# A graph attention kernel: places outside a visit's node block get an index beyond the table, and the gathers leave those rows out

## The chip, the cores and the metric

One core of one Trainium2 chip. The kernel is written by hand in Bass: every engine has its own instruction stream, and streams meet through semaphores only. The metric is the device time of one execution in microseconds (us); fewer is better. Engines: PE (TensorE), DVE (VectorE), ACT (ScalarE), POOL (GpSimd) and SP (SyncE), which here issues DMAs only.

## What is computed

A graph of 6250 nodes and 200,000 edges, sorted by destination (`dst`), goes through three layers of graph attention; a linear-attention block and a layer of 8 experts follow. The change concerns the graph layers:

```python
xh = (h @ W).reshape(n, heads, d)
a_s = (xh * att_src).sum(-1)
a_d = (xh * att_dst).sum(-1)
alpha = jax.nn.leaky_relu(a_s[src] + a_d[dst], NEG_SLOPE)
amax = jax.ops.segment_max(alpha, dst, num_segments=n)
e = jnp.exp(alpha - amax[dst])
z = jax.ops.segment_sum(e, dst, num_segments=n)
alpha = e / (z[dst] + 1e-16)
out = jax.ops.segment_sum(xh[src] * alpha[:, :, None], dst, num_segments=n)
```

For each edge the row of its source node (256 features and 4 scores, 260 f32, 1040 bytes) is needed, weighed, and added into its destination's row.

## The kernel before

Nodes lie in 49 blocks of 128, edges in 782 tiles of 256 (two halves of 128, one edge on each partition). Since edges are sorted by destination, a tile belongs to one block, or, where a border between two blocks cuts it, to two. The kernel walks through (tile, block) pairs, called visits: 782 + 48 = 830 of them, in 83 windows of 10. A visit handles the edges of its tile that lie in its block. A cut tile is visited twice, and each time the edges of the other block have no effect, because their place in the one-hot matrix `OH` (destination within the block against the partition's number) is all zero. The last tile is filled up with padding edges of destination -1, which lie in no block.

**The walk** (`prepare_walk`, once) works out the visits. On POOL it gathers, by indices, the destination, the next destination and the source of every place (`Dg`, `Ng`, `Sg`); DVE turns them to f32 (`Df`, `Nf`, `Sf`, L328 to L330), subtracts the block's first node (`rel`, L333), marks where a destination ends (`last`, L334), and writes bf16 copies and masks. PE turns `Sf`, `rel` and `last` so that edges lie on partitions (L389), when `rows_ready` has counted all of them; the result is `srcT`, `relT`, `lastT`.

**An edge stage** (`edge_phase`, one for each layer) runs these streams over the 83 windows:

- ACT makes a window's indices as int32 (`make_index`, L1090), five windows ahead.
- POOL gathers (L1079): for each window 20 indirect DMAs of 128 rows each from the table `rows` in HBM (6272 rows) into `G`, a ring of four windows. Ahead of every fourth one `wait_apart` waits until the window four before has been summed, and increments a semaphore.
- DVE adds the scores (`sum_scores`, L1418, the first reader of what was gathered), finds the greatest score of each destination by scans, builds `OH` (L1511), weighs the rows in place (L1519), and adds PE's sums into `acc` (L1537).
- PE multiplies `OH` with the weighed rows (L1273), and turns and spreads small tiles for DVE.
- SP loads masks and one-hot rows; the linear-attention block's tiles run in between on all engines.

Between the stages, `node_phase` makes the next layer's table. After the third follow the router (`final_phase`, which scatters rows to the experts' slots with indirect DMAs, L1942) and the experts (which add their results with accumulating indirect DMAs, L2360). At the start of an edge stage DVE clears its small buffers (L1382 to L1390) and then enters the loop with `turn_onehots` (L1400). `G` is not cleared before: every place of it is written by a gather before it is read.

Of the kernel before, what the change touches and what calls it, by code (L numbers as in the profile page):

```python
# [17 lines left out]
ALU = mybir.AluOpType  # L18
# [3 lines left out]
P = 128  # L22
# [5 lines left out]
NPAD = NB * P  # L28
# [11 lines left out]
GC = -(-NG // P)  # L40
TC = -(-(TG + 1) // P)
BIG = float(2.0 ** 120)
SLOPE = 0.2
LN_EPS = 1e-5
RING = 4
EX = 8
# [32 lines left out]
def wait_apart(eng, sem, value, passed):  # L79

    eng.wait_ge(sem, value)
    eng.sem_inc(passed, 1)  # L85
# [33 lines left out]
def prepare_walk(nc, src, dst, st, dr):  # L119
# [6 lines left out]
    with Phase(nc, "walk") as ph:  # L126
# [21 lines left out]
        Sg = ph.sb("Sg", [P, GC, 2, P], I32)  # L148
        Df = ph.sb("Df", [P, GC, 2, P])
        Nf = ph.sb("Nf", [P, GC, 2, P])  # L150
        Sf = ph.sb("Sf", [P, GC, 2, P])
        rel = ph.sb("rel", [P, GC, 2, P])
        relb = ph.sb("relb", [P, GC, 2, P], BF16)
        last = ph.sb("last", [P, GC, 2, P])
        lanes = ph.sb("lanes", [P, GC, 2, 3, P], BF16)
# [17 lines left out]
        rows_ready = ph.sem("rows_ready")  # L173
# [114 lines left out]
        def _(v):  # L288
            ch = Chain(v, dve)
# [37 lines left out]
            v.wait_ge(src_rows, 16 * GC)  # L327
            ch.add(v.tensor_copy(Df[:, :, :, :], Dg[:, :, :, :]))  # L328
            ch.add(v.tensor_copy(Nf[:, :, :, :], Ng[:, :, :, :]))
            v.tensor_copy(Sf[:, :, :, :], Sg[:, :, :, :]).then_inc(rows_ready, 1)  # L330
            ch.wait()
            for c in range(GC):
                v.tensor_scalar(rel[:, c, :, :], Df[:, c, :, :], blk[:, c:c + 1], None, ALU.subtract).then_inc(rows_ready, 1)  # L333
            v.tensor_tensor(last[:, :, :, :], Df[:, :, :, :], Nf[:, :, :, :], ALU.not_equal).then_inc(rows_ready, 1)  # L334
            for c in range(GC):
                v.tensor_scalar(relb[:, c, :, :], Df[:, c, :, :], blk[:, c:c + 1], None, ALU.subtract).then_inc(rel_ready, 1)
# [21 lines left out]
            for c in range(GC):  # L358
                n = min(P, NG - c * P)
# [80 lines left out]
def node_phase(nc, layer, st, io, dr):  # L440
# [8 lines left out]
    with Phase(nc, f"node{layer}") as ph:  # L449
# [105 lines left out]
        def _(g):  # L555
            g.memset(att[:, :, :], 0.0).then_inc(att_clear, 1)
            g.memset(eps[:, :], LN_EPS).then_inc(consts, 1)
            if first:
# [19 lines left out]
        def _(v):  # L578
# [13 lines left out]
            if not first:  # L592
# [3 lines left out]
                c0.link(v.tensor_scalar(zr[:, :, :], sums, 0.5, 1.0, ALU.is_ge, ALU.subtract))  # L596
                c0.add(v.scalar_tensor_tensor(out=lr[:, :, :], in0=tu[:, :, :], scalar=SLOPE, in1=tu[:, :, :],
                                              op0=ALU.mult, op1=ALU.max))
# [180 lines left out]
def edge_phase(nc, layer, st, io, dr):  # L779
# [11 lines left out]
    CHUNKS = WG // 2  # L791
    KEPT = 3 * H
    with Phase(nc, f"edges{layer}") as ph:
        G = [ph.sb(f"G{r}", [P, WS, GW]) for r in range(RING)]
        index = [ph.sb(f"index{r}", [P, WS], I32) for r in range(RING)]
# [38 lines left out]

        cleared = ph.sem("cleared")
        index_ready = ph.sem("index_ready")
        gathered = [ph.sem(f"gathered{r}") for r in range(RING)]
        masks_in = [ph.sem(f"masks_in{r}") for r in range(RING)]
        rels_in = ph.sem("rels_in")
# [94 lines left out]
        def over_windows(eng, step, ahead, early, mixes=True):  # L934

            rounds = (NW - ahead) // RING

            def unrolled(a, z):
                for w in range(a, z):
                    step(w // RING, w % RING, mixes)  # L940

            def looped(a, z, mix):
                with eng.Fori(a, z) as i:
                    for n in range(RING):
                        step(i, n, mix)

            if mixes:
                unrolled(-early, RING * FILLED)
                looped(FILLED, FULL, True)
                unrolled(RING * FULL, RING * DRAINED)  # L950
                looped(DRAINED, rounds, False)
            else:
                unrolled(-early, RING)
                looped(1, rounds, False)
            unrolled(RING * rounds, NW)
# [113 lines left out]
        @block.gpsimd  # L1069
        def _(g):  # L1070
            def step(i, n, mix):
                w = RING * i + n
                g.wait_ge(index_ready, w + 1)
                for k in range(CHUNKS):
                    if not isinstance(i, int) or i > 0:

                        wait_apart(g, summed, WG * (w - RING) + 2 * k + 2, passed_pool)
                    for s in range(4 * k, 4 * k + 4):
                        g.indirect_dma_start(G[n][:, s, 0:RW], None, dr["rows"],  # L1079
                                             bass.IndirectOffsetOnAxis(index[n][:, s:s + 1], 0)).then_inc(gathered[n], 16)  # L1080

            over_windows(g, step, 0, 0, False)

# [283 lines left out]

        @block.vector
        def _(v):
            if layer == 0:  # L1370
                v.memset(blank[:, :], 0.0).then_inc(blank_set, 1)
                v.wait_ge(blank_set, 1)
                v.tensor_scalar(blank[:, C:C + 1], lane[:, 0:1], float(NPAD), None, ALU.add).then_inc(blank_set, 1)
# [4 lines left out]
            else:  # L1378
                if layer == 2:
                    v.memset(one[:, :], 1.0).then_inc(ones_set, 1)  # L1380
                v.memset(eps[:, :], LN_EPS).then_inc(eps_set, 1)
            v.memset(masks[:, :, :], 0.0).then_inc(cleared, 1)  # L1382
# [5 lines left out]
            v.memset(left[:, :], 0.0).then_inc(cleared, 1)  # L1388
            v.memset(right[:, :], 0.0).then_inc(cleared, 1)
            v.tensor_copy(ps_iota, iota[:, :]).then_inc(cleared, 1)  # L1390
            v.wait_ge(cleared, 2 + RING + 5)
            if layer == 2:
                v.wait_ge(rows_in, 48)

# [25 lines left out]
            def leak(i, n):  # L1420
                w = RING * i + n
                v.wait_ge(tu_ready, w + 1)
                v.scalar_tensor_tensor(out=alpha[n][:, :, 0:WS], in0=tu[:, :, :], scalar=SLOPE, in1=tu[:, :, :],
                                       op0=ALU.mult, op1=ALU.max).then_inc(alpha_ready, 1)
# [350 lines left out]
def final_phase(nc, st, io, dr, ff):  # L1775
# [12 lines left out]
    with Phase(nc, "final") as ph:  # L1788
# [133 lines left out]
        def _(g):  # L1922
            g.memset(eps[:, :], LN_EPS).then_inc(consts, 1)
            g.memset(eps2[:, :], LN_EPS * LN_EPS).then_inc(consts, 1)
            g.memset(upper[:, :], 1.0).then_inc(shapes, 1)
# [22 lines left out]
        def _(v):  # L1948
# [5 lines left out]
            c0.link(v.tensor_scalar(zr[:, :, :], sums, 0.5, 1.0, ALU.is_ge, ALU.subtract))  # L1954
            c0.add(v.scalar_tensor_tensor(out=lr[:, :, :], in0=tu[:, :, :], scalar=SLOPE, in1=tu[:, :, :],
                                          op0=ALU.mult, op1=ALU.max))
# [220 lines left out]
        def _(a):  # L2177
# [11 lines left out]
            def std2(b):  # L2189

                slot = b % TILE_RING
                a.wait_ge(stats2_ready, b + 1)
                a.activation(sd2[:, slot, :], mv2[:, slot, 1:2], ACT.Sqrt, bias=eps2[:, :], scale=1.0 + LN_EPS).then_inc(sd2_ready, 1)

# [330 lines left out]
def build(nc, io, out):  # L2525
# [12 lines left out]
    with ExitStack() as ctx:  # L2538
# [4 lines left out]
        with ExitStack() as inner:  # L2543
            def sbi(name, shape, dt=F32):
                return inner.enter_context(nc.sbuf_tensor(name, shape, dt))

            st["srcT"] = sbi("srcT", [P, NG, 2])
            for n in ("relT", "lastT"):
                st[n] = sbi(n, [P, NG, 2], BF16)
            st["words"] = sbi("words", [P, NW], I32)  # L2550
            prepare_walk(nc, io["src"], io["dst"], st, dr)

            st["acc"] = sbi("acc", [P, NB, GW])
            st["AD"] = sbi("AD", [P, NB, H])
            st["terms"] = sbi("terms", [P, NB, H, 3], BF16)
            st["own"] = sbi("own", [P, NB, H])
            with ExitStack() as mx:
                for n, shape in (("WT", [P, 2, 3 * C]), ("W1T", [P, 2, C]), ("W2T", [P, 2, C]), ("KV", [P, 2, KW]),
                                 ("columns", [P, 3, 2])):
                    st[n] = mx.enter_context(nc.sbuf_tensor(n, shape, F32))  # L2560
                turn_weights(nc, st, io)
                node_phase(nc, 0, st, io, dr)
                for layer in range(3):
                    edge_phase(nc, layer, st, io, dr)
                    if layer < 2:
                        node_phase(nc, layer + 1, st, io, dr)
            ff = {"W1": sbi("W1", [P, EX, 2, FH]), "W2": sbi("W2", [P, EX, HC, C]), "b1": sbi("b1", [P, EX, FH]),
                  "gamma": sbi("gamma", [P, 2]), "beta": sbi("beta", [P, 2]),
                  "ownerF": sbi("ownerF", [P, NT]), "owner": sbi("owner", [P, NT], I32), "place": sbi("place", [P, NT], I32)}
            final_phase(nc, st, io, dr, ff)  # L2570
            experts(nc, st["ident"], io, ff, dr, out)
# [24 lines left out]
```

## Time and profile before

| | us |
|---|---|
| median of 3 runs (7948.16 to 7955.39) | 7954.11 |
| the profiled execution | 7955.8 |
| its span in the profile | 7953.9 |
| the three gather stages (first gather to last) | 2087.3, 2086.5, 2090.2 |

The span is what the profiler sees from the first to the last instruction; the execution's own time has 1.9 us around it. In the rows below, times are us unless marked ns. A group of instructions reads: line, engine, operation, output<-inputs, count, busy time, mean duration of one, idle time of the engine just before them, and what ended that idle time ("issue" means nothing that the profile shows). POOL's busy time for a DMA is the time in which its descriptors are made, not the time in which the data moves.

### The profile page before, as it was taken

To read this page: it belongs to the slowest core of one execution; us is meant where nothing else is said; L and a number is where in the kernel's file an instruction comes from. 1 tells how busy PE (TensorE), PEld (TensorE's weight loads), DVE (VectorE), ACT (ScalarE), POOL (GpSimd) and SP (SyncE) were. 2 spreads that over 40 slices of the span, in tenths; PEclk is the share of its full clock that TensorE was granted. 3 is DMA by queue.
4 is the path that set the end of the run, shared out by engine and by line. 5 is a ranking of instruction groups with operands and counts; after the bars stand their busy time and mean duration, and the time that the engine had idled before them with its cause. 6 is when DMAs were issued, how large, how long until landed. Compare 5 with 4: busy or idle time off the path is not lost. (4 is left out here: it accounts for less than half of the span.)

```text
span 7953.9 us, 126156 instructions
## 1 busy us (share of the span) xinstructions
PE 4797.8 (60%) x21725; PEld 3533.1 (44%) x21726; DVE 5554.6 (70%) x14915; ACT 1766.7 (22%) x6047; POOL 5232.2 (66%) x5533
## 2 busy tenths in 40 slices
PE   3366666656566466666666655576666655542697
PEld 2244444444443344444444433355555544432455
DVE  4477777777778577777777777677777777778343
ACT  1211111111102122222211113133333311114233
POOL 3677777777753777777777744777777777723332
PEclk6788888877775688888877775788888877765899
DMA  3555555555543455555544434555554444436233
GB/s 111 153 168 168 168 168 168 164 160 160 161 119 98 139 145 145 143 144 146 144 138 135 135 91 129 143 145 146 146 146 146 140 136 135 135 116 194 62 55 79
DMA packets 541213, 1098.87 MB, mean 138 GB/s; under 512 B 136235, under 2 KB 333026, under 8 KB 540534
## 3 DMA queue, kind: packets, MB, share of 16 engines
q0 software_dynamic: 274368, 731.65, 33.5%
q1 hardware_dynamic: 265190, 361.56, 14.7%
q14 instruction: 443, 3.63, 0.1%
q8 instruction: 60, 0.98, 0.1%
q10 hardware_dynamic: 1152, 1.05, 0.0%
HBM read 953.92 MB, written 148.64 MB: 139 GB/s over the span
## 5 line engine op out<-in xcount | busy, mean ns | idle before, releaser
L1079 POOL DMA_INDIRECT edges_G<-rows,edges_index x4980 | 4746.7, 953 | 1548.0 <-issue 1482.5
L1273 PE MATMUL edges_ps_o<-edges_G,edges_OH 128*128 128x264 f32 x9960 | 3237.0, 478 | 2236.1 <-DVE acc L1537 2171.1
L1273 PEld LDWEIGHTS edges_ps_o<-edges_G,edges_OH 128*128 128x128 f32 x9960 | 2227.3, 237 | 2953.7 <-DVE acc L1537 2275.8
L1519 DVE TENSOR_TENSOR edges_G<-edges_G,edges_ps_c 128x1024 f32<-128x1024 f32 x1245 | 1502.9, 1207 | 0.0
L1537 DVE TENSOR_TENSOR acc<-acc,edges_ps_o 128x264 f32 x2490 | 1052.3, 423 | 251.8 <-DVE acc L1537 134.5
L1418 DVE TENSOR_TENSOR edges_tu<-edges_ad,edges_G 128x80 f32<-128x80 f32 x249 | 74.9, 301 | 1251.2 <-DMA edges_G<-rows,edges_index 1251.2
L1511 DVE TENSOR_TENSOR edges_OH<-edges_ps_c,relT 128x512 f32<-128x512 f32 x1245 | 847.4, 681 | 10.3 <-issue 2.6
L1098 ACT ACTIVATE edges_node<-terms 128x12 bf16 x2490 | 487.1, 209 | 118.0 <-issue 58.0
L1116 ACT ACTIVATE edges_fade<-edges_ps_s 128x4 f32<-128x4 f32 x249 | 43.3, 174 | 2075.1 <-PE edges_ps_s L1240 2043.1
L1106 ACT ACTIVATE edges_ps_c<-edges_diff 128x80 f32<-128x80 f32 x249 | 60.0, 241 | 1794.6 <-DVE edges_diff L1499 1793.5
L2360 POOL DMA_INDIRECT x<-experts_Y,experts_token x105 | 162.1, 1544 | 374.4 <-issue 220.2
L1405 DVE TENSOR_SCALAR edges_OHT<-edges_rels,lane 128x1280 bf16<-128x1280 bf16 x498 | 270.6, 585 | 0.0
L766 PE MATMUL node_psB<-node_Wx,node_hT 128*128 128x264 f32 x588 | 249.1, 570 | 0.0
L1942 POOL DMA_INDIRECT xslot<-final_XH,final_slots x98 | 104.8, 1069 | 210.0 <-DVE final_slots L2128 181.9
L566 POOL DMA_DIRECT2D rows<-node_ext x147 | 80.4, 547 | 245.2 <-DVE node_Hn L676 125.7
L1231 PE MATMUL edges_ps_s<-edges_node,edges_OHT 128*128 128x12 bf16 x4980 | 161.7, 168 | 127.3 <-DVE edges_OHT L1405 100.7
L2383 PE MATMUL experts_psH<-W,experts_xs 128*128 x420 | 211.2, 626 | 42.5 <-issue 42.3
L1231 PEld LDWEIGHTS edges_ps_s<-edges_node,edges_OHT 128*128 128x128 bf16 x4980 | 161.2, 96 | 167.8 <-issue 87.7
L2480 DVE TENSOR_TENSOR experts_hid<-experts_psH,b 128x512 f32<-128x512 f32 x105 | 72.6, 692 | 226.0 <-PE experts_psH L2383 226.0
L2398 PE MATMUL experts_psY<-W,experts_hT 128*128 x840 | 199.4, 380 | 0.9 <-DVE experts_hT L2487 0.9
L1260 PEld LDWEIGHTS edges_ps_s<-edges_dropped,edges_front 128*128 128x128 f32 x498 | 155.6, 313 | 49.9 <-issue 3.5
L757 PE MATMUL node_psA<-ident,node_Hn 128*128 128x128 f32 x294 | 90.6, 406 | 141.1 <-DVE node_Hn L676 93.5
(336 smaller groups left out, 6350.8 us busy)
## 6 DMA issues: line engine op xcount, KB each, us to landing
edges_rels<-rel SPq DMA_DIRECT2D x249, 640.0 KB
edges_G<-rows,edges_index POOLq DMA_INDIRECT x4980
xslot<-edges_blank SPq DMA_DIRECT2D x80, 650.0 KB
edges_links<-links SPq DMA_DIRECT2D x1992, 0.1 KB
rows<-node_ext POOLq DMA_DIRECT2D x147, 130.0 KB, 2.5
edges_masks<-lanes SPq DMA_DIRECT2D x996, 15.0 KB
experts_X<-xslot SPq DMA_DIRECT2D x105, 130.0 KB, 2.1
node_rows<-rows SPq DMA_DIRECT2D x98, 130.0 KB, 2.1
```

The costliest lines, as they stand in the source:

```text
L766: mm = pe.matmul(psB[slot % 2][:, 0:RW + H], hT[:, slot % TILE_RING, k, :], Wx[:, k, :], start=(k == 0), stop=(k == 1))
L1079: g.indirect_dma_start(G[n][:, s, 0:RW], None, dr["rows"], bass.IndirectOffsetOnAxis(index[n][:, s:s + 1], 0)).then_inc(gathered[n], 16)
L1098: ins = a.activation(node[n][:, g, :], terms[:, bass.ds(b, 1), :, :].rearrange("p a h k -> p (a h k)"), ACT.Copy)
L1231: mm = pe.matmul(ps_ad[:, s * KEPT:(s + 1) * KEPT], OHT[:, s, :], node[n][:, s // 2, :], start=True, stop=True)
L1273: mm = pe.matmul(ps_o[BANK_OF[g]][:, 0:GW], OH[:, 2 * g + j, :], G[n][:, 2 * g + j, :], start=(j == 0), stop=(j == 1))
L1405: v.tensor_scalar(OHT[:, s, :].rearrange("p s e -> p (s e)"), rels[:, c * WG * P:(c + 1) * WG * P], lane[:, 0:1], None, ALU.is_equal).then ...
L1511: v.tensor_tensor(OH[:, 4 * k:4 * k + 4, :], ps_iota.unsqueeze(1).broadcast_to([P, 4, P]), rel.unsqueeze(2).broadcast_to([P, 4, P]), ALU.i ...
L1519: v.tensor_tensor(g4[:, :, :, 0:D], g4[:, :, :, 0:D], ps_w[:, 4 * k:4 * k + 4, :].unsqueeze(3).broadcast_to([P, 4, H, D]), ALU.mult).then_ ...
L1537: v.tensor_tensor(a, a, ps_o[BANK_OF[g]][:, 0:GW], ALU.add).then_inc(added, 1)
L2360: g.indirect_dma_start(dr["x2"], bass.IndirectOffsetOnAxis(token[:, slot, :], 0), Y[:, slot, :], None, compute_op=ALU.add).then_inc(y_out, 16)
L2383: mm = pe.matmul(psH[slot % 2][:, :], xs[:, slot % 2, k, :], W1[:, bass.ds(e, 1), k, :].rearrange("p a f -> p (a f)"), start=(k == 0), sto ...
L2398: mm = pe.matmul(psY[slot % 2][:, 0:C], hT[:, slot % 2, c * P:(c + 1) * P], W2[:, bass.ds(e, 1), c, :].rearrange("p a o -> p (a o)"), star ...
```

## The change

In the walk, after `rel`, two tiles `off` are made: 16384 where `rel` is below 0, and 16384 where it is above 127; both are added to `Sf`, so that a place outside its visit's block asks for a row beyond the table. The gathers get a bound, 6271, and leave out a row whose index is above it. The bound reaches the instruction in a register that is written ahead of each gather. A row left out keeps what was in `G`; so that this is never undefined, DVE clears all four windows of `G` at the start of each edge stage, the first window ahead of all else, and POOL's gathers of the first four windows wait for it (`blanked`).

```diff
+NOWHERE = 16384.0
+assert NOWHERE >= NPAD
...
+        off = ph.sb("off", [P, 2, GC, 2, P])
...
             ch.add(v.tensor_copy(Nf[:, :, :, :], Ng[:, :, :, :]))
-            v.tensor_copy(Sf[:, :, :, :], Sg[:, :, :, :]).then_inc(rows_ready, 1)
+            ch.add(v.tensor_copy(Sf[:, :, :, :], Sg[:, :, :, :]))
             ch.wait()
             for c in range(GC):
                 v.tensor_scalar(rel[:, c, :, :], Df[:, c, :, :], blk[:, c:c + 1], None, ALU.subtract).then_inc(rows_ready, 1)
+            v.wait_ge(rows_ready, GC)
+
+            for k, (edge, beyond) in enumerate(((-0.5, ALU.is_lt), (P - 0.5, ALU.is_gt))):
+                ch.add(v.tensor_scalar(off[:, k, :, :, :], rel[:, :, :, :], edge, NOWHERE, beyond, ALU.mult))
+            ch.wait()
+            ch.link(v.tensor_tensor(Sf[:, :, :, :], Sf[:, :, :, :], off[:, 0, :, :, :], ALU.add))
+            v.tensor_tensor(Sf[:, :, :, :], Sf[:, :, :, :], off[:, 1, :, :, :], ALU.add).then_inc(rows_ready, 1)
             v.tensor_tensor(last[:, :, :, :], Df[:, :, :, :], Nf[:, :, :, :], ALU.not_equal).then_inc(rows_ready, 1)
...
+        blanked = ph.sem("blanked")
...
                         wait_apart(g, summed, WG * (w - RING) + 2 * k + 2, passed_pool)
+                    else:
+                        g.wait_ge(blanked, CHUNKS * n + k + 1)
                     for s in range(4 * k, 4 * k + 4):
                         g.indirect_dma_start(G[n][:, s, 0:RW], None, dr["rows"],
-                                             bass.IndirectOffsetOnAxis(index[n][:, s:s + 1], 0)).then_inc(gathered[n], 16)
+                                             bass.IndirectOffsetOnAxis(index[n][:, s:s + 1], 0),
+                                             bounds_check=NPAD - 1, oob_is_err=False).then_inc(gathered[n], 16)
...
+            def blank_rows(n):
+                for k in range(CHUNKS):
+                    v.memset(G[n][:, 4 * k:4 * k + 4, :], 0.0).then_inc(blanked, 1)
+
+            blank_rows(0)
             if layer == 0:
                 v.memset(blank[:, :], 0.0).then_inc(blank_set, 1)
...
             v.tensor_copy(ps_iota, iota[:, :]).then_inc(cleared, 1)
+            for n in range(1, RING):
+                blank_rows(n)
             v.wait_ge(cleared, 2 + RING + 5)
+            v.wait_ge(blanked, RING * CHUNKS)
```

On DVE, the start of the first edge stage stands so before (line numbers are those of each kernel):

```order
126 L1371 MEMSET edges_blank 128x260
127 L1373 TENSOR_SCALAR edges_blank<-lane 128x1
128 L1375 MEMSET edges_v 128x2x2
129 L1376 MEMSET edges_kv 128x260
130 L1382 MEMSET edges_masks 128x1540
```

and, from the same place to the loop's first instruction, after:

```order
129 L1387 MEMSET edges_G 128x1056 x5
130 L1391 MEMSET edges_blank 128x260
131 L1393 TENSOR_SCALAR edges_blank<-lane 128x1
132 L1395 MEMSET edges_v 128x2x2
133 L1396 MEMSET edges_kv 128x260
134 L1402 MEMSET edges_masks 128x1540
...
141 L1410 COPY edges_ps_c<-iota 128x128
142 L1387 MEMSET edges_G 128x1056 x15
143 L1423 TENSOR_SCALAR edges_front<-edges_ps_c,edges_rels 128x128
```

Five memsets of `G` stand ahead of what was first, fifteen more ahead of the loop.

## Rows read from the trace of the kernel before

**Rows 1.** The page: busy time (share of the span) and instructions; bytes of HBM.

```profile
PE 4797.8 (60%) x21725; PEld 3533.1 (44%) x21726; DVE 5554.6 (70%) x14915; ACT 1766.7 (22%) x6047; POOL 5232.2 (66%) x5533
...
HBM read 953.92 MB, written 148.64 MB: 139 GB/s over the span
```

**Rows 2.** The page, costliest groups: busy, mean ns, idle before and what ended it.

```profile
L1079 POOL DMA_INDIRECT edges_G<-rows,edges_index x4980 | 4746.7, 953 | 1548.0 <-issue 1482.5
...
L1418 DVE TENSOR_TENSOR edges_tu<-edges_ad,edges_G 128x80 f32<-128x80 f32 x249 | 74.9, 301 | 1251.2 <-DMA edges_G<-rows,edges_index 1251.2
...
L2360 POOL DMA_INDIRECT x<-experts_Y,experts_token x105 | 162.1, 1544 | 374.4 <-issue 220.2
...
L566 POOL DMA_DIRECT2D rows<-node_ext x147 | 80.4, 547 | 245.2 <-DVE node_Hn L676 125.7
```

**Rows 3.** Windows, first to last gather of each layer: length, each engine's busy time.

```profile
243.88:2331.18 2087.30, 1270.77 (x5884) 941.75 (x5884) 1471.44 (x3640) 313.75 (x1400) 1581.55 (x1660) 0.79 0.57 164
2589.27:4675.75 2086.48, 1250.65 (x6084) 957.33 (x6084) 1526.38 (x3982) 441.62 (x1547) 1580.73 (x1660) 0.80 0.49 141
4941.10:7031.30 2090.20, 1311.25 (x6178) 987.00 (x6178) 1516.09 (x3884) 529.39 (x1647) 1584.44 (x1660) 0.80 0.49 141
```

In these rows the busy times are in the order PE, PEld, DVE, ACT, POOL, followed by the granted clock, the DMA engines' share and GB/s.

**Rows 4.** Timeline of POOL inside layer 0: start, duration, instruction, [idle before].

```profile
1003.57 0.95 POOL L1079 DMA_INDIRECT edges_G<-rows,edges_index  x1 [0.30 <-issue]
1004.83 0.95 POOL L1079 DMA_INDIRECT edges_G<-rows,edges_index  x1 [0.30 <-issue]
1006.08 0.95 POOL L1079 DMA_INDIRECT edges_G<-rows,edges_index  x1 [0.30 <-issue]
1007.34 0.95 POOL L1079 DMA_INDIRECT edges_G<-rows,edges_index  x1 [0.31 <-issue]
1008.59 0.95 POOL L1079 DMA_INDIRECT edges_G<-rows,edges_index  x1 [0.30 <-issue]
```

**Rows 5.** Line 1079 alone: duration in ns as minimum/median/maximum, first and last start.

```profile
L1079 POOL DMA_INDIRECT edges_G<-rows,edges_index x4980: 942/949/1282, 243.9 to 7030.4; - x200
```

**Rows 6.** Waits of POOL: us in total, times, longest.

```profile
POOL edges_G L1079 <- issue: 1482.5, 4863, 0.3
...
POOL edges_G L1079 <- PE edges_ps_o L1273: 32.3, 106, 0.3
```

**Rows 7.** Groups of DVE in the walk, 0 to 130 us.

```profile
L334 DVE TENSOR_TENSOR walk_last<-walk_Df,walk_Nf 128x1792 f32<-128x1792 f32 x1 | 2.0, 2018 | 0.0
...
L333 DVE TENSOR_SCALAR walk_rel<-walk_Df,walk_blk 128x256 f32<-128x256 f32 x7 | 1.9, 346 | 0.0
...
L340 DVE TENSOR_SCALAR walk_lanes<-walk_last 128x1792 bf16<-128x1792 f32 x1 | 1.1, 1090 | 0.0
```

**Rows 8.** Timeline of the walk around the rows' conversion.

```profile
55.48 1.09 DVE L328 CAST walk_Df<-walk_Dg 128x1792 f32<-128x1792 int32 x1 [23.41 <-DMA walk_Sg<-src_pad,walk_grpI]
...
58.50 1.92 DVE L333 TENSOR_SCALAR walk_rel<-walk_Df,walk_blk 128x256 f32<-128x256 f32 x7
60.34 2.02 DVE L334 TENSOR_TENSOR walk_last<-walk_Df,walk_Nf 128x1792 f32<-128x1792 f32 x1
...
62.41 0.69 PE L389 MATMUL walk_ps_tr<-ident,walk_Sf 128*128 128x128 f32 x2 [36.17 <-DVE walk_last L334]
```

**Rows 9.** Timeline of the start of the first edge stage.

```profile
243.29 0.28 DVE L1371 MEMSET edges_blank<- 128x260 f32 x1 [10.69 <-PEq L102]
...
243.88 1.02 POOL L1079 DMA_INDIRECT edges_G<-rows,edges_index  x1 [11.56 <-ACT edges_index L1090]
...
247.04 0.35 DVE L1400 TENSOR_SCALAR edges_front<-edges_ps_c,edges_rels 128x128 f32<-128x128 f32 x1 [0.29 <-DMA edges_rels<-rel]
```

**Rows 10.** Timeline of POOL, last scatters of the router; the last two have 106 rows.

```profile
7388.24 0.96 POOL L1942 DMA_INDIRECT xslot<-final_XH,final_slots  x1 [0.30 <-issue]
7389.51 1.57 POOL L1942 DMA_INDIRECT xslot<-final_XH,final_slots  x1 [0.31 <-issue]
7391.38 1.56 POOL L1942 DMA_INDIRECT xslot<-final_XH,final_slots  x1 [0.30 <-issue]
```

## The prediction, made before the changed kernel was run

> **What bounds the kernel now.** I read the page first, then stages, then POOL in time. The busy shares name no winner: DVE 70%, POOL 66%, PE 60% [rows 1]. The groups do. The 4980 row gathers of L1079 cost POOL 4746.7 us, and nearly all its idle time before them (1482.5 of 1548.0 us) is put down to "issue", so to nothing that the profile shows; while DVE, the busiest engine, stands 1251.2 us in one place, `edges_tu`, waiting for those gathers to land [rows 2]. By stages: the gathers' three stages, first gather to last, are 6264 of the 7953.9 us, and in each of them DVE is busy only 70 to 73% [rows 3]. In time the reader sees the pattern: one gather of 0.95 us, a gap of 0.30 us, the next gather, without an exception [rows 4]. The median gather is 949 ns, and the longest wait put down to the sums that free a buffer is that same 0.3 us [rows 5, 6]. So a window (20 gathers) takes 20 x 1.254 = 25.1 us whatever else happens, and 83 windows 2082 us, against stages of 2086 to 2090 us [rows 3]. In the edge stages the pace is POOL's time for one gather: **1 ns more or less on each gather is 4980 ns, or 5.0 us, in the end**. DVE's wait (1251.2 us / 249 windows = 5.0 us) is what a faster POOL could take before DVE became the bound.
>
> **What the change drops.** The 830 visits hold 830 x 256 = 212,480 places, and each of the 200,000 edges lies in its block in exactly one of them, so 12,480 places (5.87%) get an index beyond the table; 37,440 over three layers. They are concentrated: each of the 48 block borders cuts one tile that is visited twice, which gives two gathers with part of their rows and one with none, some 3 x 48 = 144 of 1660 gathers a layer (where a border falls on a tile's middle it is fewer, the padding adds a few). All others keep 128 rows.
>
> **Part by part.**
>
> *The index (walk).* On DVE two more TENSOR_SCALAR and two more TENSOR_TENSOR over 128x1792 f32, ahead of `walk_last`. TENSOR_TENSOR of that size: 2.02 us; TENSOR_SCALAR: 1.09 us in one piece (L340), 7 x 0.346 = 2.4 us in seven pieces (L333) [rows 7]. Sum 2 x 1.09 + 2 x 2.02 = 6.2 us, at most 8.9. No cover: DVE runs without a gap from 55.48 us on, PE's transposes and SP's stores wait for what comes behind [rows 8]. **+6.2 us.**
>
> *The blanks.* Twenty DVE memsets of 128x1056 f32 a layer, five ahead of everything and fifteen ahead of the loop. A memset of 260 f32 is 0.28 us [rows 9]; four times the elements, 1.1 us each, 22 us a layer. What waits: POOL's first gather of a layer, now behind the first memset. It started at 243.88, DVE's first instruction at 243.29 [rows 9]; the memset would end at 244.4: 0.5 to 0.6 us late, three times, **+1.8 us**. The k-th four gathers come 5 us apart, their memsets 1.1 us apart, so the later ones are ahead. SP's mask loads, queued behind `cleared`, start 5.6 us later. DVE's own loop starts at 247.04 [rows 9] + 22 = 269 us; the first window's last gather is generated at 243.9 + 25.1 = 269 us, so DVE comes late by 2 or 3 us at most, with 5.0 us to spare in every later window and a ring of four windows before POOL would feel it. If that cover were gone, 3 x 21 = 63 us.
>
> *The bound in a register.* Each gather now has a register write ahead of it on POOL. The trace has such sequencer work already: a wait and an increment ahead of every fourth gather, and the loop's ahead of every eightieth; yet the gap is 0.30 or 0.31 us before every gather [rows 4]. That work runs while an earlier gather is generated. Cost 0; at most 0.01 us x 4980 = 50 us.
>
> *POOL's wait on `blanked`* stands only ahead of the first four windows, and is covered by the above.
>
> *The gather itself*, where the trace has no row: none is checked against a bound. Nearest rows: a plain DMA of 128 rows of the same length takes 0.547 us, the indexed one 0.953 [rows 2]. The 406 ns between them are what POOL does for 128 indices, 3.2 ns each: read the index, scale it, add the base, store. Call it four steps, some 100 ns a step (an estimate from these two rows). The end from below: the indexed scatter, another form of the same instruction, takes 0.96 [rows 10] against 0.95, +10 ns. The far end from above: the accumulating scatter, 1.544 us [rows 2], +593 ns. A compare per index is nearer to the first than to the second, and at most one more of the four steps: 10 to 100 ns. I take **+60 ns**. A dropped place can give back at most its share: 5.87% of 406 ns = 24 ns, or of the whole 953 ns, 56 ns. I take **-24 ns**. Net +36 ns x 4980 = **+179 us**.
>
> *Fewer bytes.* 37,440 x 1040 B = 39 MB less to read. The pace is set by the 1.254 us between two gathers on POOL, not by when one lands, so 0.
>
> **Sum.** 6.2 + 1.8 + 179 = 187 us on the profiled execution's 7955.8 us (span 7953.9), which lies 1.7 us above the median 7954.11. **8141 us, say 8140, +2.3%.** Own range of this case: 10 - 24 = -14 ns (-70 us) to +100 ns (+498 us), with 8 us on top: 7890 to 8460.
>
> **Rivals.**
>
> *R1, faster: the check is in the 949 ns already, and a dropped place is stepped over.* [...] Against it: no row shows a gather becoming shorter with fewer rows; the two scatters of 106 rows at 7389.5 and 7391.4 us take 1.57 and 1.56 us, longer than those of 128 rows [rows 10]. Price: -24 to -56 ns, -119 to -279 us, and +8: 7683 to 7843, middle 7763. It decides where the check costs less than 24 (56) ns a gather.
>
> *R2, no difference: a dropped place is written out like any other (as an empty transfer), and the check is free.* Then only the 8 us are left: 7962, +0.1%. The trace speaks for it in one thing, that a plain DMA's 128 rows take 0.547 us, little beside its fixed part if the 3.2 ns per index are any measure; against it, that with indices the same 128 rows take 406 ns more [rows 2]. The Trainium skill (DMA: Bandwidth & Descriptors, Anatomy of one DMA, SWDGE path) says that generating descriptors is small and that many can be emitted before the added cost shows: a rule against this change. By that rule 37,440 descriptors fewer buy nothing, and the sum would be these 7962 us instead of R1's; the trace does not agree for indexed DMAs, by those 406 ns.
>
> *R3, slower where rows are missing: a gather with holes falls into the form that the 106-row scatters have.* 3 x 144 x 0.61 us = 264, and 8: 8228.
>
> *R4, much slower: any checked gather takes the longer form*, as the accumulating scatter with 128 rows does: 593 ns x 4980 = 2953 us, and 8: 10,915. Against it: the scatter without accumulation keeps 0.96.
>
> **How the numbers follow.** Forecast 0.45 (a check per index is what the new words of the instruction ask for, and giving back is bounded at 24 to 56 ns), R1 0.25, R2 0.13, R3 0.07, R4 0.10. Within 0.2% (16 us, about what a measurement of this kernel can tell from no change) means within 5 ns of 1254 per gather. Faster: R1 and the lowest end of the forecast, 0.28. Same: R2's core and the strip of the forecast around zero, 0.15. Slower: the rest of the forecast, R3, R4, 0.57. Range 7690 to 8460: it takes in R1 but its lowest end, R2, R3 and the forecast's own range, and leaves out R4 and the two tips, some 0.16.
>
> **What would show it.** In the profile after, the gather's median against 949 ns: 975 to 1050 for the forecast, 890 to 930 on the mean for R1, 949 for R2, a two-humped distribution (949 and some 1560) for R3, all near 1540 for R4. The gap of 0.30 us unchanged shows the register write hidden; 0.33 or more shows it on the path. HBM read falls from 953.92 MB by 39 MB if the rows are really left out [rows 1]; if it does not, the change does not do what it says. `walk_last` starts 6 to 9 us later, the first gather of a layer 0.6 us later. DVE's wait at `edges_tu` grows with POOL's pace: 5.0 us a window now, 5.7 by the forecast, 3.9 to 4.5 by R1. I would be wrong if the generation of a gather depended on how many rows it keeps more than on how each is tested.

## The result, and the profile after

The changed kernel takes **8240.74 us** (median; 8234.96 to 8244.10), against 7954.38 us for the kernel before in the same series: **1.036 times the time, 95% interval 1.0349 to 1.0371**, so 3.6% slower. The profiled execution took 8224.15 us, its span is 8222.5 us, 268.6 us more than before. (The timed executions lie 17 us above the profiled one; what those 17 us are, no run here shows.)

The page's first part, its lines on DMA, and the groups that answer to [rows 1] and [rows 2]:

```profile
PE 4808.8 (58%) x21725; PEld 3541.2 (43%) x21726; DVE 5602.8 (68%) x14979; ACT 1766.0 (21%) x6047; POOL 5498.0 (67%) x5533
...
DMA packets 541234, 1060.26 MB, mean 129 GB/s; under 512 B 145490, under 2 KB 342332, under 8 KB 540534
...
q0 software_dynamic: 274368, 692.86, 30.8%
...
HBM read 953.92 MB, written 148.64 MB: 134 GB/s over the span
...
L1092 POOL DMA_INDIRECT edges_G<-rows,edges_index x4980 | 5013.7, 1007 | 1552.6 <-issue 1460.0
...
L1441 DVE TENSOR_TENSOR edges_tu<-edges_ad,edges_G 128x80 f32<-128x80 f32 x249 | 74.9, 301 | 1453.8 <-DMA edges_G<-rows,edges_index 1453.8
```

The gathers (L1079, now L1092) grew by 5013.7 - 4746.7 = **267.0 us** of POOL's time; their idle time stayed (1552.6 against 1548.0). That is the whole difference of the spans (268.6) to within 2 us. DVE waits longer for them at `edges_tu`, 1453.8 / 249 = 5.8 us a window where it was 5.0.

The three stages, first gather to last (as [rows 3]: after the length PE, PEld, DVE, ACT, POOL, granted clock, DMA share, GB/s):

```profile
248.50:2426.30 2177.80, 1276.13 (x5884) 942.95 (x5884) 1485.98 (x3662) 312.60 (x1396) 1671.89 (x1660) 0.78 0.53 151
2685.00:4862.20 2177.20, 1246.46 (x6084) 961.72 (x6084) 1533.20 (x4002) 440.42 (x1542) 1671.25 (x1660) 0.79 0.45 129
5126.80:7303.10 2176.30, 1327.73 (x6178) 995.36 (x6178) 1533.51 (x3905) 528.20 (x1642) 1670.44 (x1660) 0.78 0.45 130
```

Each is 86 to 91 us longer, 267.3 us in all; nothing else in the span changed by more than a few us. In time, POOL in layer 0, beside [rows 4]:

```profile
1003.63 1.00 POOL L1092 DMA_INDIRECT edges_G<-rows,edges_index  x1 [0.30 <-issue]
1004.94 0.99 POOL L1092 DMA_INDIRECT edges_G<-rows,edges_index  x1 [0.31 <-issue]
1006.24 1.00 POOL L1092 DMA_INDIRECT edges_G<-rows,edges_index  x1 [0.30 <-issue]
```

The gap is still 0.30 us; the gather went from 0.95 to 1.00. The line alone, beside [rows 5] (minimum/median/maximum in ns):

```profile
L1092 POOL DMA_INDIRECT edges_G<-rows,edges_index x4980: 994/998/1331, 248.5 to 7302.1; - x200
```

The shortest gather of all takes 994 ns. The edge lists say which gathers have rows left out (144 of 1660 a layer, 51 of them with no row left); the median of the untouched gathers, of those that lost a part and of those that lost all 128 rows is 998 ns each. **A gather without a single row costs POOL what a full one costs.**

What became of the rows is read from the transfers. The kernel before had these lines:

```profile
DMA packets 541213, 1098.87 MB, mean 138 GB/s; under 512 B 136235, under 2 KB 333026, under 8 KB 540534
...
q0 software_dynamic: 274368, 731.65, 33.5%
```

The gathers' queue moves 38.79 MB less, in exactly as many packets (274,368). 37,440 rows x (1040 - 4) B = 38.79 MB: each row left out is still sent, as a transfer of 4 bytes. The sizes of the packets say the same. A full packet carries four rows (4160 B); after the change 9255 packets more have 16 B, all four rows left out, and 51 have 1052 B, 108 have 2088 and 51 have 3124, with three, two and one left out: 37,440 rows in all, each with 4 bytes. The page's HBM read did not move at all (953.92 MB both times).

At the start of a stage, beside [rows 9] (start, duration, instruction, [idle before]):

```profile
246.62 0.94 DVE L1387 MEMSET edges_G<- 128x1056 f32 x1 [10.76 <-PEq L104]
...
271.16 0.94 DVE L1387 MEMSET edges_G<- 128x1056 f32 x1 [0.17 <-issue]
272.20 0.35 DVE L1423 TENSOR_SCALAR edges_front<-edges_ps_c,edges_rels 128x128 f32<-128x128 f32 x1
```

The first gather (248.50 in the line above) starts 1.88 us after DVE's first instruction, where it was 0.59: 1.3 us late. DVE enters its loop at 272.20 instead of 247.04, and the stage does not show it: of the 90.5 us by which this stage is longer, its gathers take 90.3 (1671.89 - 1581.55). In the walk, beside [rows 8]:

```profile
56.17 1.09 DVE L331 CAST walk_Df<-walk_Dg 128x1792 f32<-128x1792 int32 x1 [23.37 <-DMA walk_Sg<-src_pad,walk_grpI]
...
61.27 2.10 DVE L340 TENSOR_SCALAR walk_off<-walk_rel 128x1792 f32<-128x1792 f32 x2
63.40 2.02 DVE L342 TENSOR_TENSOR walk_Sf<-walk_Sf,walk_off 128x1792 f32<-128x1792 f32 x1
65.46 2.02 DVE L343 TENSOR_TENSOR walk_Sf<-walk_Sf,walk_off 128x1792 f32<-128x1792 f32 x1
67.41 2.02 DVE L344 TENSOR_TENSOR walk_last<-walk_Df,walk_Nf 128x1792 f32<-128x1792 f32 x1
```

From `walk_Df` to `walk_last` it is 11.24 us, where it was 4.86: 6.4 us for the four new instructions.

### The profile page after: what moved, and what is told of

It is laid out like the page before. It is cut to its first block and busy times, and to the rows that moved or that the text cites. A ratio compares the mean times of both kernels' runs of the same rounds, so it can differ in the third digit from the quotient of the medians.

```text
span 8222.5 us, 131213 instructions
## 1 busy us (share of the span) xinstructions
PE 4808.8 (58%) x21725; PEld 3541.2 (43%) x21726; DVE 5602.8 (68%) x14979; ACT 1766.0 (21%) x6047; POOL 5498.0 (67%) x5533
## 3 DMA queue, kind: packets, MB, share of 16 engines
q0 software_dynamic: 274368, 692.86, 30.8%
HBM read 953.92 MB, written 148.64 MB: 134 GB/s over the span
## 5 line engine op out<-in xcount | busy, mean ns | idle before, releaser
L1092 POOL DMA_INDIRECT edges_G<-rows,edges_index x4980 | 5013.7, 1007 | 1552.6 <-issue 1460.0
L1441 DVE TENSOR_TENSOR edges_tu<-edges_ad,edges_G 128x80 f32<-128x80 f32 x249 | 74.9, 301 | 1453.8 <-DMA edges_G<-rows,edges_index 1453.8
```

Source lines behind the costliest of these rows:

```text
L1092: g.indirect_dma_start(G[n][:, s, 0:RW], None, dr["rows"], bass.IndirectOffsetOnAxis(index[n][:, s:s + 1], 0), bounds_check=NPAD - 1, oob_ ...
```

## The experiments

Times are compared with the kernel before on the same chip, which stood at 7940.01 us (E1, E2, E3, E5), 7937.09 us (E4, E7, E8) and 7958.70 us (E9).

### E1: the bound alone

```diff
-    bass.IndirectOffsetOnAxis(index[n][:, s:s + 1], 0)).then_inc(gathered[n], 16)
+    bass.IndirectOffsetOnAxis(index[n][:, s:s + 1], 0),
+    bounds_check=NPAD - 1, oob_is_err=False).then_inc(gathered[n], 16)
```

> The kernel before, with nothing changed but that every gather carries the bound 6271 and the register write ahead of it; no index is beyond the table, no buffer is cleared, the walk is as before. Theory A (the bound is a flat price of the instruction, the same with and without dropped rows): median gather 998 ns as in the changed kernel, against 949; 49 ns x 4980 = 244 us, and some 20 us for gathers lengthened beside DVE's work, so 8200 to 8225 us. Theory B (the dropped rows cost, the bound itself little): median 949 to 960, 7955 to 8010 us. Theory C (walk, memsets and waits cost): as before, 7954 us.

Measured: 8239.15 us, ratio 1.0376 [1.0359, 1.0393].

```profile
L1079 POOL DMA_INDIRECT edges_G<-rows,edges_index x4980: 994/998/1324, 249.8 to 7316.2; - x200
```

No index is beyond the table here, and no row is left out; yet the median gather takes the 998 ns of the changed kernel, and the shortest 994. The kernel is 299 us slower than the kernel before, where the whole change made 286; the intervals of the two ratios overlap. The price is that of asking. This is theory A, though the time lies above the 8200 to 8225 us that it gave; B, by which the price depends on what is left out, and C, by which it lies in the walk, the memsets and the waits, fall.

### E2: everything but the bound

```diff
-NOWHERE = 16384.0
+NOWHERE = 0.0
...
-    bounds_check=NPAD - 1, oob_is_err=False).then_inc(gathered[n], 16)
```

(The walk's four instructions, the blanks and POOL's waits stay; the indices keep their values.)

> The changed kernel without the bound and with 0 in place of 16384: the walk's four operations, the twenty memsets a layer and the waits for them stay, no index is beyond the table and no gather has a bound or a register write. Theory A: median gather 949 ns, and only the fixed part of the prediction is left, 6.2 us in the walk and 1.8 us at the stages' starts: 7954 + 8 = 7962 us. Theory C (the uncovered rest is larger than predicted): 7975 to 8020 us, with DVE or SP late at the start of each stage.

Measured: 7953.27 us, ratio 1.0016 [1.0007, 1.0026], so 13 us more (6 to 21). The prediction had 8 us for these parts.

```profile
L1091 POOL DMA_INDIRECT edges_G<-rows,edges_index x4980: 942/946/1273, 256.1 to 7029.9; - x200
```

The median of 946 ns lies 3 ns below the 949 of the trace before. The kernel before is 14 us faster on this chip, too (7940.01 against 7954.38), which is an estimated 3 ns for each of 4980 gathers, so the chip may be the reason. Against E1 on the same chip the bound is worth 998 - 946 = 52 ns, and POOL's gathers take 5025.2 us there against 4732.3 here: 293 of E1's 299 us.

### E3: half of the rows left out

```diff
-    bounds_check=NPAD - 1, oob_is_err=False).then_inc(gathered[n], 16)
+    bounds_check=NPAD // 2 - 1, oob_is_err=False).then_inc(gathered[n], 16)
```

> The changed kernel with the bound at 3135, so that about half of all rows are left out (their sums are wrong by that). Theory A (a dropped row costs POOL what a kept one costs): median gather still 998 ns, time as the changed kernel, 8230 to 8245 us, though the software queue moves about 320 MB less. Theory D (a dropped row gives back its share of the index work, 3.2 ns each by the prediction, hidden so far because only 5.87% are dropped): 64 x 3.2 = 203 ns less, median some 800 ns, edge stages a sixth shorter. Theory B (a dropped row costs more): median above 1050 ns.

Measured: 8220.66 us, ratio 1.0356 [1.0339, 1.0373].

```profile
q0 software_dynamic: 274368, 382.40, 20.0%
...
L1092 POOL DMA_INDIRECT edges_G<-rows,edges_index x4980 | 5005.6, 1005 | 1552.9 <-issue 1462.3
...
L1092 POOL DMA_INDIRECT edges_G<-rows,edges_index x4980: 994/998/1347, 255.0 to 7301.3; - x200
```

Nearly half of the bytes of the queue are gone (382.40 MB are left of 731.65), the packets are as many as ever, and the median gather is at 998 ns. Theories B and D fall. The ratio is that of the changed kernel (1.036), as theory A has it. Against E1 the time is 18 us lower, although E2's parts are in it: leaving half the rows out gives back some 30 us at most, 6 ns a gather. POOL's gathers show 19.6 us of it (5025.2 - 5005.6), not in the median but in fewer lengthened gathers (below).

### E4: the bound's register written once per stage

```diff
+bound = g.alloc_register(f"bound{layer}")
+g.reg_mov(bound, NPAD - 1)
...
-    bounds_check=NPAD - 1, oob_is_err=False).then_inc(gathered[n], 16)
+    bounds_check=bound, oob_is_err=False).then_inc(gathered[n], 16)
```

(Against E1.)

> As the kernel with the bound alone, but the bound's register is written once for each edge stage instead of ahead of each gather. If the register writes run while earlier gathers are generated (the prediction's step): gap between gathers still 0.305 us, median gather 998 ns, and 8239 us as with 4980 writes. If they are part of the price: up to 49 ns a gather comes back, some 7995 us.

Measured: 8230.69 us, ratio 1.0370 [1.0353, 1.0388], as E1. The median gather is 999 ns. The 4980 register writes cost nothing that these intervals can tell. Where they run, the trace of the changed kernel shows (duration in ns as minimum/median/maximum):

```profile
L1092 POOLq MOVE  x4980: 29/29/38, 247.7 to 7286.1; - x200
```

Of these writes on POOL's sequencer (POOLq), 4801 begin between two gathers, at the median 25 ns after the end of the one before, and only 179 run while a gather is made. They lie in the gap of 0.30 us, which is as long without them.

### E5: an index beyond the bound as an error

```diff
-    bounds_check=NPAD - 1, oob_is_err=False).then_inc(gathered[n], 16)
+    bounds_check=NPAD - 1, oob_is_err=True).then_inc(gathered[n], 16)
```

(Against E1; no index is beyond the bound.)

> As the kernel with the bound alone, but an index beyond it would be an error instead of being left out; none is beyond it. Theory A1 (the price is that of comparing with a bound): median gather 998 ns as with the bound alone. Theory A2 (the price is that of being ready to leave a row out): 949 ns.

Measured, one execution: 8294.09 us.

```profile
L1079 POOL DMA_INDIRECT edges_G<-rows,edges_index x4980: 1007/1012/1352, 249.7 to 7369.1; - x200
```

Neither expectation came: the other form of the bound costs 14 ns more a gather. So the price is not that of being ready to leave rows out (A2 falls); it is paid in either form. That it is the comparing which costs fits both, but no run separates the comparing from the rest of what a bound asks for.

### E7 and E8: 64 rows, without and with the bound

```diff
-    g.indirect_dma_start(G[n][:, s, 0:RW], None, dr["rows"],
-                         bass.IndirectOffsetOnAxis(index[n][:, s:s + 1], 0)).then_inc(gathered[n], 16)
+    g.indirect_dma_start(G[n][0:64, s, 0:RW], None, dr["rows"],
+                         bass.IndirectOffsetOnAxis(index[n][0:64, s:s + 1], 0)).then_inc(gathered[n], 16)
```

(Against E2; E8 has `bounds_check=NPAD - 1, oob_is_err=False` as well. The rows of the other 64 partitions are not fetched.)

> The kernel with the walk's additions and the memsets, no bound and nothing beyond the table, but each gather fetches only the rows of the first 64 partitions (the sums lack the other half). This measures the share per index that the prediction took as 406 ns for 128 indices. By that share: 949 - 64 x 3.2 = 746 ns a gather, 1 us less on 5 gathers, 7953 - 1010 = some 6940 us if DVE could follow, which it cannot quite (it has 5.0 us a window to spare, the gathers 4.1 us less). If an instruction's time is fixed whatever its rows: 949 ns, 7953 us. If fewer rows fall into a longer form, as the two scatters of 106 rows did: near 1550 ns, above 10,500 us.

> The same with 64 rows a gather and with the bound 6271 on each. If the bound's 49 ns are paid per index: 24 or 25 ns above the run with 64 rows and no bound. If they are paid once per instruction: 49 ns above it.

Measured: E7 7718.69 us, ratio 0.9728 [0.9712, 0.9744]; E8 7912.55 us, 0.9971 [0.9960, 0.9982]. The gather's line in each:

```profile
L1091 POOL DMA_INDIRECT edges_G<-rows,edges_index x4980: 888/895/1223, 252.2 to 6796.6; - x200
```

```profile
L1091 POOL DMA_INDIRECT edges_G<-rows,edges_index x4980: 927/934/1271, 249.5 to 6988.1; - x200
```

None of E7's three expectations came (746, 949, near 1550 ns). Sixty-four indices fewer save 946 - 895 = 51 ns, 0.8 ns an index. It is not the bytes: E3 moved about as few (382.40 MB on this queue, E7 400.18) and its median stayed. On a straight line through these two numbers of rows, which no third number tests, some 100 of a gather's 946 ns hang on the indices and 844 do not. The bound costs 39 ns at 64 rows and 52 (998 against E2's 946) at 128: on such a line some 26 ns whatever the number, and 0.2 ns an index. That is between E8's two expectations. Since one form's median moves by 3 ns from chip to chip, these shares are rough.

### E9: whole gathers left out instead of rows

If the instruction is what costs, then what can be saved is the instruction. This is built on the kernel before. The walk counts, on PE, the places beyond their block for each gather, and packs a flag per gather into a word per window (`empty`); POOL branches.

```diff
+def unless_empty(s):
+    with g.If(((word >> s) & 1) == 0):
+        gather(s)
+    with g.Else():
+        g.dma_start(G[n][0:16, s, 0:4], dr["rows"][0:16, 0:4]).then_inc(gathered[n], 16)
...
+word = g.value_load(st["empty"][0:1, bass.ds(w, 1)], min_val=0, max_val=2 ** WS - 1)
+with g.If(word == 0):
+    chunks_of(gather)
+with g.Else():
+    chunks_of(unless_empty)
```

> The kernel before, with whole gathers left out instead of rows, and no bound. After the walk's turned places are there, DVE marks those beyond their block, PE counts them per gather (four products with a matrix of ones), DVE packs a flag per gather into a word per window; in the window, POOL reads the word, runs the 20 gathers straight through where it is zero, and else branches at each gather: where all 128 places are beyond, a plain copy of 16 partitions x 16 B stands in its place. By the edge lists that is 51 of 1660 gathers a layer, in 48 of the 83 windows. Theory A (an instruction of POOL is the unit that costs, and what its sequencer does between two is hidden): 153 gathers of 949 ns become plain copies of at most 545 ns (what the plain copies of rows took before), -62 us; the walk is 6 to 12 us longer; in all -50 to -56, that is 7900 on a chip where before stands at 7954 (ratio 0.993 to 0.994); the gap between gathers stays 0.30 us in all windows. Rival B (branches are not hidden, since 960 windows-with-a-flag gathers a layer pass one each): the gap in the windows with a flag grows; at 20 ns a branch the gain is gone (2880 x 20 = 58 us), and at 200 ns the kernel stands 500 us above the kernel before.

Measured: **7860.24 us, ratio 0.9875 [0.9858, 0.9891]**: 98 us faster than the kernel before, and nearly twice the gain expected. POOL's groups, and its timeline around one copy:

```profile
L1104 POOL DMA_INDIRECT edges_G<-rows,edges_index x4827 | 4611.4, 955 | 1501.7 <-issue 1434.2
...
L1118 POOL DMA_DIRECT2D edges_G<-rows x153 | 82.2, 538 | 0.2
```

```profile
535.76 0.95 POOL L1104 DMA_INDIRECT edges_G<-rows,edges_index  x1 [0.30 <-issue]
536.71 0.56 POOL L1118 DMA_DIRECT2D edges_G<-rows  x1
537.57 1.13 POOL L1104 DMA_INDIRECT edges_G<-rows,edges_index  x1 [0.30 <-issue]
539.01 0.95 POOL L1104 DMA_INDIRECT edges_G<-rows,edges_index  x1 [0.30 <-issue]
```

On POOL 135.3 us of gathers and 46.3 us of gaps are gone (4746.7 - 4611.4 and 1548.0 - 1501.7), and 82.2 us of copies are added: 99.4 us less. The first gather starts 8.4 us later, behind the longer walk (252.3 against 243.9), which leaves 91 of the 94.9 us between the two profiles' spans (7953.9 and 7859.0). What the expectation missed is the gap: a plain copy follows the gather before it at once, so 153 gaps of 0.30 us go too. Against that, a gather right behind a copy is longer (989 ns at the median of 144; the 1.13 us above is one of them), which takes some 7 us off the gain. Rival B falls: in the windows with a flag, where each gather has a branch ahead of it, the gap between two gathers is 0.305 us at the median and 0.315 at most, as without.

```profile
L1115 POOLq COMPARE_BRANCH  x5607: 34/38/55, 521.0 to 6923.0; - x194
```

Of these branches 3465 run while POOL is busy with a gather or a copy, and most others in the gap. The Trainium skill (Advanced Engine Details and Errata, Control Flow Timing) gives about 108 ns for a compare-and-branch, by which 2880 of them would be an estimated 311 us on the path. The trace has 38 ns for one, so 109 us for 2880, and none of it is on the path: the gap does not grow by 10 ns.

## Why the prediction was right, and where it was wrong

**The mechanism held.** In the edge stages the time is set by POOL's time per gather: +267.0 us on POOL, +267.3 us in the three stages, +268.6 us in the span. The forecast (8140 us, slower) named the cause that E1 shows by itself, a price of the bound paid by each gather. The rivals fall: R1 because the bound is paid for (E1) and a row left out does not shorten the median gather (E3); R2 in its second half, since a row left out is indeed sent like any other, but the check is not free; R3 because the gathers with rows missing take the same 998 ns; R4 because the longest gather takes 1331 ns. Against R1 and for R3 the prediction held the scatters of 106 rows, which take longer than those of 128; with 64 rows a gather is shorter, 895 ns (E7), and why those scatters are long stays open. "Within 5 ns" for 0.2% is a slip: 16 us over 4980 gathers are 3.2 ns; the result is too far off for that to matter.

**The register** was costed at nothing, and E4 and the unchanged gap show it. The reason given does not hold: the writes run not while an earlier gather is made but in the gap behind it (E4), and so do most increments of the waits ahead of every fourth gather from which the prediction argued (1131 of 1185 before). The walk: 6.2 us worked out, 6.4 between the same two instructions. The blanks were hidden as argued, DVE entering its loop 3 us later than the 269 worked out; the first gather came 1.3 us late instead of 0.6. E2 prices these parts together at 13 us (6 to 21) where the sum had 8, which lies within the interval.

**The check itself** was taken at +60 ns and measured at 49 (949 to 998), inside the bounds of 10 and 100. But the way to it was wrong. It divided the 406 ns between an indexed and a plain DMA by 128 indices and read 3.2 ns an index, in four steps of about 100 ns. E7 shows 0.8 ns an index, by which some 100 of those 406 ns hang on the indices and three quarters do not. The four steps are not seen in any run. And about half of the check (26 of 52 ns) is paid once a gather, not for each index (E7, E8). That the value came out near was luck.

**The step that failed is the give-back**, "I take -24 ns" for 5.87% of rows left out. It is 0 at the median: the row's transfer is made all the same, of 4 bytes. This term alone is 24 ns x 4980 = 120 us, and with the check 11 ns too dear (-55 us) the net was put at +36 ns where it is +49: 65 us. The two errors have opposite signs, and that the sum came no further off is luck too. The sum had 179 us for the gathers; with these 65 it is 244, and the other 22 us or so of POOL's 267.0 are gathers that take longer than the rest. Of 4980, 136 lay more than 50 ns above the median before and 329 after, and the time above the median grew from 25.7 to 47.8 us. The prediction had no term for this. With the bound alone (E1) it is 428 gathers and 59.3 us, with half the rows left out (E3) 255 and 40.0, without the bound (E2) 145 and 25.9. That the bound brings them is not shown, since with 64 rows it is the other way: 386 and 54.0 us without it (E7), 235 and 51.7 with it (E8). Of the 329, 42% overlap in time with DVE's one-hot instruction `edges_OHT`, of the other gathers 4%; whether this is the cause wasn't tried, and stays open.

The Trainium skill's rule in R2 (DMA: Bandwidth & Descriptors, Anatomy of one DMA, SWDGE path: generating descriptors is a small part, and many can be emitted before it shows) was set aside on the strength of the 406 ns. E7 agrees with the rule: 64 rows fewer save 51 of 946 ns.

**One test was badly chosen.** "HBM read falls by 39 MB if the rows are really left out" failed: the page's figure stayed at 953.92 MB, also in E3 where the queue's bytes halve. The rows are left out; the bytes of the DMA queue tell it. Whether memory is read for a row that is left out, no view here shows.

## What to carry to other kernels

When an engine that makes descriptors sets the pace, count its instructions, not its rows or bytes: here an indirect DMA of 128 rows cost POOL 946 ns, one of 64 rows 895, and one whose rows were all left out by the bound as much as a full one with a bound (998). A bound on an indirect DMA is not free (49 ns on 949 and 52 on 946 here), so it belongs where an index may really be bad, not where it is to save work. To save work, skip the instruction: a register write or a branch ahead of each of these gathers did not lengthen the gap of 0.30 us between two.

## What the runs showed of the hardware that was not expected

- A row left out by the bound is sent as a 4-byte transfer; packets stay as many (274,368, four rows in a packet of a gather), bytes fall (731.65 to 692.86 MB).
- The page's HBM read follows what the gathers ask for, not what the queue moves: 953.92 MB unchanged with half the rows left out by a bound, but 933.59 MB in E9, 20.33 MB lower, just as much as the queue moves less (731.65 - 711.32).
- Between two gathers there is a gap of 0.30 us (300 to 315 ns within a stage before); a plain copy behind a gather starts with no gap (0.2 us in sum for 153). Register writes and branches find room in that gap.
